# Adaptive-layernorm retention block: the transposes of k for chunks 4 to 15 moved from TensorE to the DMA queue

**Profile.** One profiled execution on the slowest core, in us unless ns is written; L12 is line 12 of the kernel. 1 busy time (PEld: TensorE's weight loads), 2 busy tenths in 40 slices (PEclk: granted clock), 3 DMA queues, 4 the chain that ended last, 5 costly groups with the idle time before them and its releaser, 6 DMA issues.

```text
span 391.5 us, 7615 instructions; the slowest of 8 cores (388.1 to 391.5 us)
## 1 busy us (share of the span) xinstructions
PE 320.4 (82%) x2713; PEld 169.6 (43%) x2754; DVE 241.0 (62%) x510; ACT 160.7 (41%) x240; POOL 43.3 (11%) x72
## 2 busy tenths in 40 slices
PE   0042765899999999999999999999779878999672
PEld 0041323345555545555545545555434444555340
DVE  0152473556657577646583453997689838887595
ACT  1178037006734206734102344334303566676750
POOL 4026000000000000000020001020259300000000
PEclk9999999799999999999999999999999989999776
DMA  7999999999956592000029600990431422599818
GB/s 157 207 192 170 226 220 200 202 199 172 209 151 110 84 141 60 3 2 2 2 49 162 223 2 2 155 253 28 98 116 28 81 55 50 160 265 254 215 54 321
DMA packets 29140, 51.64 MB, mean 132 GB/s; under 512 B 19311, under 2 KB 19567, under 8 KB 26928
## 3 DMA queue, kind: packets, MB, share of 16 engines
q0 software_dynamic: 8080, 29.76, 41.2%
q1 hardware_dynamic: 20448, 19.95, 18.6%
q10 hardware_dynamic: 576, 1.45, 1.3%
HBM read 60.20 MB, written 8.39 MB: 175 GB/s over the span
## 4 chain that ended last, share of the span: by engine, by line
PE 61%; DVE 14%; DMA 11%; issue 6%; ACT 5%; SPq 0%; POOL 0%; DVEq 0%; ACTq 0%; POOLq 0%
PE ps_a L821 27%; PE ps_a L812 13%; DMA ybf<-wm 9%; PE ps_b L840 3%; PE ps_b L953 3%; PE psY L888 2%; PE psY L879 2%; ACT qf L607 2%; DVE lst L263 2%; DMA xa<-x 2%; PE psM L789 2%; DVE lst L264 2%; PE psM L979 1%; PE psKV L967 1%; DVE qf L480 1%
## 5 line engine op out<-in xcount | busy, mean ns | idle before, releaser
L812 PE MATMUL ps_a<-hT,wq_sb 128*128 128x512 bf16 x247 | 59.4, 396 | 5.5 <-DVE hT L288 3.2
L381 DVE TENSOR_TENSOR st<-ps_b,kb_sb 128x512 bf16<-128x512 f32 x64 | 41.2, 685 | 31.3 <-PE ps_b L840 31.3
L821 PE MATMUL ps_a<-wv_sb,hT 128*128 128x512 bf16 x240 | 57.7, 380 | 2.1 <-issue 1.9
L821 PE MATMUL ps_a<-wk_sb,hT 128*128 128x512 bf16 x249 | 57.3, 379 | 1.5 <-DVE kt L370 0.8
L361 DVE SCALAR_TENSOR_TENSOR qf<-ps_a,kf_sb,tabq 128x512 bf16<-128x512 f32 x32 | 24.0, 751 | 28.1 <-PE ps_a L812 28.1
L812 PEld LDWEIGHTS ps_a<-hT,wq_sb 128*128 128x128 bf16 x256 | 25.1, 100 | 36.2 <-issue 10.7
L519 ACT ACTIVATE sd<-mv,epst 128x1 f32<-128x1 f32 x32 | 9.5, 296 | 73.0 <-DVE mv L266 61.2
L566 ACT CAST vt<-ps_a 128x512 bf16<-128x512 f32 x32 | 18.7, 585 | 46.1 <-PE ps_a L821 46.1
L821 PEld LDWEIGHTS ps_a<-wk_sb,hT 128*128 128x128 bf16 x256 | 24.3, 98 | 28.7 <-issue 1.9
L370 DVE TENSOR_TENSOR kt<-ps_a,kf_sb 128x512 bf16<-128x512 f32 x32 | 22.0, 686 | 20.1 <-PE ps_a L821 20.0
L821 PEld LDWEIGHTS ps_a<-wv_sb,hT 128*128 128x128 bf16 x256 | 22.6, 98 | 26.1
(11 more groups left out here) (145 smaller groups left out, 412.0 us busy)
## 6 DMA issues: line engine op xcount, KB each, us to landing
ybf<-wm POOLq DMA_DIRECT2D x10, 1024.0 KB, 21.7
xa<-x SPq DMA_DIRECT2D x14, 512.0 KB, 13.2
xa<-x POOLq DMA_DIRECT2D x8, 512.0 KB, 22.6
out<-xa SPq DMA_DIRECT2D x8, 512.0 KB, 3.6
wq_sb<-wq POOLq DMA_DIRECT2D x8, 256.0 KB, 33.2
wk_sb<-wk POOLq DMA_DIRECT2D x2, 1024.0 KB, 38.4
wv_sb<-wv POOLq DMA_DIRECT2D x2, 1024.0 KB, 52.7
wq_sb<-wo POOLq DMA_DIRECT2D x1, 2048.0 KB, 16.9
```

Of the source, the lines that this page charges most:

```text
L381: done(v.tensor_mul(st[c % 2][:, 1024 * gg + 512 * rnd:1024 * gg + 512 * (rnd + 1)], ps_b[:, 512 * gg:512 * (gg + 1)], mask), ("S", c, rnd))
L812: mm = t.matmul(ps, wq[:, 1024 * h + 128 * dc:1024 * h + 128 * (dc + 1)], hT[c % 3][:, 512 * dc:512 * (dc + 1)], start=(dc == 0), stop=(dc ...
L821: mm = t.matmul(ps, hT[c // 4 % 3][:, 512 * dc + 128 * i:512 * dc + 128 * (i + 1)], w[:, 4096 * h + 512 * dc:4096 * h + 512 * (dc + 1)], s ...
```

**Starting point.**

| what | value |
|---|---|
| median of 3 runs | 396.87 us (396.44 to 440.54) |
| the profiled execution's own time | 393.04 us |
| its span, slowest core | 391.5 us |
| TensorE busy in the span | 320.4 us (82%) |
| TensorE busy, 100 to 280 us, by stretches of 20 us | 18.25 to 20.00 of 20, the most of them above 19.5 |
| VectorE busy, same stretches | 8.57 to 16.07 of 20 |
| ScalarE busy, same stretches | 4.19 to 11.15 of 20 |
| granted TensorE clock, 100 to 300 us | 1.00 |
| 16 DMA engines' mean busy share, 160 to 180, 200 to 220, 220 to 240, 240 to 260 us | 0.01, 0.81, 0.16, 0.74 |
| load of `wo` on GpSimd's queue | issued at 200.9 us, landed 16.9 us later |
| loads of the last two `wm` parts on GpSimd's queue | issued at 242.1 and 242.6 us |
| first of four x loads into `wk` on GpSimd's queue | issued at 255.6 us |

**Task.**

```python
q = (h @ W_q.T).reshape(B, T, H, Dh)          # k, v alike
decay = where(diff >= 0, gammas[:, None, None] ** maximum(diff, 0), 0)
qk = einsum('bthd,bshd->bhts', q, k)
attn = qk * decay[None] / sqrt(Dh)
y = einsum('bhts,bshd->bthd', attn, v)
# group norm of y, then y @ W_o.T; x = x + ga * that
# second layernorm, a small FFN (1024 -> 64 -> 64*16 -> 64 -> 1024); x = x + gb * that
```

**Modification.** For chunks 4 to 15 SyncE issues a DMA transpose from `kt` to `kfm` once VectorE has written the chunk's second k block and the scores of the chunk four before have been computed. TensorE's eight products and ScalarE's copy remain for chunks 0 to 3. The scores wait for the transpose's semaphore, and so does the overwriting of `kt` four chunks on.

```diff
-KTURN_AT = {POS["k", c, 1] + 1: c for c in range(NCH)}
+KTURN_AT = {POS["k", c, 1] + 1: c for c in range(4)}
...
+        + [f"s_kT{i}" for i in range(4)]
...
                         v.wait_ge(S["t_P"], c - 3)
-                        v.wait_ge(S["t_kT"], c - 3)
+                        if c < 8:
+                            v.wait_ge(S["t_kT"], c - 3)
+                        else:
+                            v.wait_ge(S[f"s_kT{c % 4}"], 16 * (c // 4 - 1))
...
             def turned_k(c):
-                if c >= 4:
-                    sc.wait_ge(S["t_S"], 2 * (c - 4) + 2)
                 sc.wait_ge(S["t_kT"], c + 1)
...
             for c in range(8, NCH):
                 x_load(c)
+            for c in range(4, NCH):
+                s.wait_ge(S["d_seq"], vm[("blk", POS["k", c, 1])])
+                s.wait_ge(S["t_S"], 2 * (c - 4) + 2)
+                s.dma_start_transpose(kfm[c % 4][:].rearrange("p (d t) -> p d t", d=8),
+                                      kt[c % 4][:]).then_inc(S[f"s_kT{c % 4}"], 16)
...
                 if rnd == 0:
-                    t.wait_ge(S["a_kT"], c + 1)
+                    if c < 4:
+                        t.wait_ge(S["a_kT"], c + 1)
+                    else:
+                        t.wait_ge(S[f"s_kT{c % 4}"], 16 * (c // 4))
...
                     proj(n)
+                if n == 66:
+                    t.wait_ge(S["d_seq"], vm["sbw"])
                 if n in KTURN_AT:
-                    if n == 66:
-                        t.wait_ge(S["d_seq"], vm["sbw"])
                     psm_free(ks, mods)
```

**Effect.** Run time went up by 6.7%.

| | before | after |
|---|---|---|
| median | 396.65 us (4 runs) | 423.33 us (420.57 to 425.50, 4 runs) |
| ratio to before | | 1.0672, 95% interval 1.0592 to 1.0751 |
| span of the profiled execution, slowest core | 391.5 us | 421.3 us |
| spans of the 8 cores | 388.1 to 391.5 us | 398.8 to 421.3 us |
| mean granted TensorE clock, slowest core | 0.964 | 0.927 |

One of the four executions of the kernel before took 440.54 us, in a second and slower state of the chip; the ratio is taken without it.

The account below looks back on a forecast made before the run. TensorE was taken to bound the kernel between 100 and 280 us. From 396.9 us, 5.4 us of turns came off and some 4 us of partial stalls at chunks 8 and 12 were added: 395.5 us, range 390.5 to 405.

Parts of the forecast that it names:

- the bound and what is saved: TensorE bounds 100 to 280 us; twelve turns of k at 0.45 us each, 5.4 us, come off the path.
- ScalarE's copies: ScalarE's twelve copies of about 1 us also go, but bring nothing, as ScalarE was waiting for TensorE there.
- chunks 4 to 7 are free: For chunks 4 to 7 the DMA engines are nearly idle; transposes land in time, 3.1 us against about 10 us available.
- how late the transposes land beside the loads: Chunks 8 and 12 meet GpSimd's queue; at 13.8 us to land, each would be 3.8 us late.
- the term of 4 us: Stalls before the scores at chunks 8 and 12: one partial stall of each pair, some 4 us in all.
- that later chunks fit once the first has stalled: Later chunks of a group queue behind the first, but their scores come some 5 us apart, so they should fit.
- The other side: Transpose pieces wait behind GpSimd's queue: chunk 8 stalls 4.5 us, chunk 12 11 us, giving 407 us; slower by over 2%: 0.22.

**Why the prediction was wrong.**

The change moved twelve transposes of k, those of chunks 4 to 15 (four chunks to a group), from TensorE to DMA transposes on SyncE's queue. The forecast was 395.5 us, within 2%, range 390.5 to 405; measured were 423.33 us against 396.65.

**The main cause.** The DMA transposes of chunks 8 to 15 are in flight together with GpSimd's large loads (`wo`, the last two parts of `wm`, and x), and landed in up to 28.4 us in place of 3.1. TensorE's scores need their results, and TensorE waited 25.2 us in all for three of them on the slowest core. With the same DMA transposes and nothing changed but the start of GpSimd's loads, held until the last transpose of the group had landed, all twelve landed in 3.0 to 4.8 us, and the kernel took 391.3 us, faster than before the change (ratio 0.9898, 0.9835 to 0.996).

**Right: the bound and what is saved.** TensorE bound the stage (on the slowest core it was busy 18.25 to 19.71 of every 20 us from 100 to 280 us before the change, where the table says up to 20.00), and each turn held it for 0.45 us, 5.4 us in all. The version with held loads gave 4.7 us between medians (396.04 to 391.3). With DMA transposes for chunks 4 to 7 alone it was 1.4 us (394.62), where 1.8 was expected, with an interval that just reaches no change. Nothing above the 5.4 us is left for ScalarE's copies, as forecast.

**Right: chunks 4 to 7 are free.** They landed in a median of 3.1 us, as forecast, and the kernel with DMA transposes for these four alone was not slower than before.

**Wrong: how late the transposes land beside the loads.** This is the step that failed. The forecast took 13.8 us from loads of x on the same queue earlier in the kernel and made chunks 8 and 12 3.8 us late each, then halved that to 4 us in all. Measured were 18.5 and 19.6 us, and waits of 9.5 and 10.5 us; with chunk 13's the term of 4 us was 25.2. There are three faults in it:

- A load of x has 128 packets of 4 KB and 16 small ones, a transpose 1024 of 256 bytes and 32 of 4 bytes, and while wo was loaded SyncE's queue got through 46 packets in 10.5 us. So the 13.8 us of a load of x did not carry over to a transpose. With plain copies of the same 256 KB, which leave out the turn and have 144 packets each, the kernel took 402.64 us, not 423.33. Up to the landing of wo the queue passed 142 packets with transposes and 148 with copies; behind it the counts differ, and a copy is another kind of transfer, so that packets and not bytes decide is supported and not settled.
- The traffic beside those loads of x was of another kind. From 85 to 115 us GpSimd's queue moved 2.74 MB in 2508 packets; beside chunk 8's transpose, 1.79 MB in 109.
- The end of GpSimd's traffic was read too early. Behind wo, at about 202 us, four loads of x are issued at once and land a median of 19.5 us later (19.8 before the change). Only wo's end at 218 was counted. Chunk 8's transpose landed at 225.6 us, when these too were done, 6.1 us after wo.

**Wrong in part: that later chunks fit once the first has stalled.** In group 2 they did. In group 3 they did not on three of the eight cores. On the slowest, chunk 13's transpose was issued at 258.6 us and landed at 287.0, 12.3 us behind chunk 12's, beside four more x loads that had started at 265.1 us. It cost 5.24 us more. SyncE's own issues were held up too, one of them for 12.2 us in place of 1.2.

**Missed: the clock.** No term of the sum had it. TensorE's granted clock fell to 0.50 around each of the three waits, and the first blocks behind it took 3.5 to 3.6 us in place of 1.9, some 6.3 us over the three waits. With the waits partly filled with products whose results nobody uses, the block behind the first ran at a granted clock of 1.00 (1.90 us), but the kernel still took 422.07 us, and chunk 12's transpose took 6.9 us longer to land; so this term is read from the trace and is not shown by a time.

**The other side, as it was named.** The strongest way to a slower kernel was, in the prediction, that each small piece of a transpose waits behind pieces of GpSimd's queue, with 4.5 and 11 us of waits and 407 us in all. In the main the runs bear out that way: the twelve transposes landed in 3.0 to 4.8 us with the loads held back and in up to 28.4 us beside them on the slowest core, while a wait piece by piece is supported by the counts of 142 and 148 packets and not settled. It was sized too small: chunk 8 waited 9.5 us, as its transpose landed beside the x loads behind wo and not right after wo, chunk 13 waited another 5.2, and the clock added its part. That chunk 12's wait came out near the 11 us (10.5) is in part luck: its transpose landed at 274.7 us, before the x loads behind which it was to land, which landed from 283 us on, and on the other cores this wait was 3.7 to 16.7 us. The case was held for the less likely one although the DMA engines were 81% busy from 200 to 220 us before the change, and 74% from 240 to 260.

**What to carry to other kernels.**

A transfer that replaces work on the bounding engine has to be priced beside the traffic of the stretch it will run in, with its number of packets in view, and up to the end of everything that is queued there and not of the first load alone. Where the loads in its way are not urgent, holding them until it has landed can cost nothing: here it turned a loss of 26.7 us into a gain of 4.7. And a wait put before TensorE can cost more than its length: in these traces the block behind a wait of 3.05 to 10.50 us took 3.5 to 3.6 us in place of 1.9, at a granted clock of 0.50 to 0.54. How much of that reaches the kernel's time is not shown.

**What the runs showed of the hardware.**

- A DMA transpose of 128 x 1024 bf16 left 1056 packets, 1024 of 256 bytes and 32 of 4 bytes (4224 packets, 1.05 MB, for four in the kernel after, 150 to 176 us). With GpSimd's loads held back it landed in 3.0 to 4.8 us on every core. On the slowest core of the kernel after it took 18.5 us for chunk 8, with 109 packets of 16 KB (1.79 MB) on GpSimd's queue from 206.0 to 216.5 us, and up to 28.4 us for chunk 13, beside the last wm part and x loads.
- From 205 us until `wo` (128 packets of 16 KB) had landed at 219.5 us, SyncE's queue passed nearly the same number of packets, 142 of 256 bytes in the kernel after or 148 of up to 2 KB with plain copies: 0.04 or 0.28 MB. Beside x loads in 4 KB packets it passed 3.5 transpose packets for each of the load's (1740 for 500), and 1.0 copy packet (139 for 141).
- The harm can go both ways: the four x loads into `wk` landed in a median of 19.3 us beside the transposes, 9.1 us beside the plain copies and 7.8 us before the change. The load of `wo` was hardly touched: 17.3, 17.5 and 16.9 us. Why the two differ is not shown.
- The issue of a transpose took SyncE 1.2 us in the median with GpSimd's loads held back (up to 2.7 on one core), and up to 12.2 us on the slowest core of the kernel after (15.9 on another), with earlier transposes still in flight.
- The cores of one program came apart: spans of 398.8 to 421.3 us, with waits for transposes of 10.5 us on one core and 27.0 on another, against 388.1 to 391.5 us before. It is not tied to a core: core 1 took 398.8 us in this execution and 423.9 in another.
